# A three-layer cross- and self-attention block with experts on 8 cores: a fixed order of steps, experts by row halves, fillers in TensorE's gaps, byte patterns, maxima in one part, held loads

## The chip, the cores and the metric

The kernel runs on the 8 NeuronCores of one Trainium2 chip, the same program on each, with no exchange between them. Two cores share one batch element of four; each computes its own half of the 512 rows at the end. The metric is the device time in microseconds of the slowest core. Engines are named TensorE (PE), VectorE (DVE), ScalarE (ACT), GpSimd (POOL) and SyncE (SP); each works off its own list of instructions in order, and semaphores tie the lists together.

## The reference

Three attention layers follow each other, then a layer of experts. x is 4 x 512 x 128, the context 4 x 154 x 128; 16 heads of 8 columns.

```python
x = L0(x, ctx, mask)                     # cross attention over 154 context rows, masked keys
x = layernorm(x + attn(x, x, x, causal)) # self attention over 512 rows
x = layernorm(x + attn(x, ctx, ctx))     # cross attention again
x = layernorm(x + moe(x))

# attn: softmax(q @ k.T / sqrt(8)) @ v per head, then @ wo + bo
# moe: w = softmax(x @ rw + rb); top 2 of 8 experts, softmax of the two weights
#      out = sum_e share[:, e] * (gelu(x @ w1[e] + b1[e]) @ w2[e] + b2[e]),  w1[e]: 128 x 512
```

## The kernel before

Work is cut into six **units** of rows: units 0 and 1 are layer 0 (256 rows each, since the core needs all 512 rows as keys of layer 1), units 2 and 3 layer 1 and units 4 and 5 layer 2 (128 rows each). Each unit has four **groups** of four heads. A unit's life is a list of **steps**, each a tuple that every engine looks up for its own part:

- `proj`, `q stack`, `k stack`, `v`: projections on TensorE; ScalarE and VectorE keep them in two parts (a rounded one and the rest), and products with 0/1 tables (`select`) spread four heads over four strips of 32 partitions.
- `a` (scores with rows on partitions), VectorE's negated maximum into `neg_max`; `cut` (VectorE cuts the maximum in two parts in `max_parts`); `max` (TensorE transposes it, VectorE adds it to `q_stack`); `b` (scores again, keys on partitions), ScalarE's exponential into `probs`; `av` (times the values, 32 columns at a time, one chunk of keys per step).
- `o`, `turn`, `turn back`, `y`, `norm`: the result is copied, transposed, divided by its sum, transposed back, multiplied by wo, added to the rows and normalised; `norm` transposes the new rows, and ScalarE keeps them as `x_t`.
- `logits`, `top two`, `share`: the router; `h`, `out`: an expert's two products with a gelu on ScalarE between them.

PSUM has two banks for `a`, two for `b`, two for `av` and two **job banks** for all other steps, taken in turn: a step that takes a job bank waits until the one two jobs earlier has been emptied.

The order of all steps is made by `schedule()`, a list scheduler with costs (`work_of`), ranks (`UNIT_RANK`, `STAGE_RANK`, `END_RANK`) and times at which loads are supposed to be in (`LOADED`). It takes at each turn a step that could start soonest, and among those within `SLACK` the one of lowest rank. Experts are in 44 work items: experts 0 and 1 for each 128 rows apart (`EARLY = 2`), those between for 256 rows at once, the last apart again. Only the eight items of the first 128 rows of experts 0 and 1 may stand before unit 5's `norm`. The order ends in a loop:

```python
    for i in range(early, len(WORK)):
        ahead = range(i, i + LEAD + 1) if i == early else range(i + LEAD, min(i + LEAD + 1, len(WORK)))
        order += [("h", k) for k in ahead] + [("out", i)]
```

SyncE issues the loads; GpSimd the two of the experts' weights. VectorE casts the causal masks behind the low part of unit 1's queries (L842, L843). Eight products with zeros warm TensorE up at the start.

## Time and profile before

| | us |
|---|---|
| median of 3 runs (174.13 to 175.24) | 175.07 |
| the profiled execution | 174.73 |
| its span on core 5, the slowest | 172.6 |
| TensorE busy in the span | 150.2 (87%) |
| VectorE busy | 100.4 (58%) |
| ScalarE busy | 84.6 (49%) |
| GpSimd busy | 31.9 (18%) |

The span goes from the first to the last instruction of a core. Matmuls are pipelined and their ends are modelled, so TensorE's busy share is not its share at full rate. Rows of the timeline merge neighbours of one kind: start, duration, engine, line, what it writes and reads, the count, and in brackets the engine's idle time just before with what ended it.

### The profile page before, as it was taken

Reading aid. Unit: us, or ns where it says so; the run is one execution under the profiler, and the core shown is the slowest. Engines: PE = TensorE matmul, PEld = TensorE weight load, DVE = VectorE, ACT = ScalarE, POOL = GpSimd, SP = SyncE. Lnnn points to the kernel's source line nnn. Section 1 sums busy time; section 2 is a strip of 40 time slices with the busy share of each in tenths; the row PEclk is TensorE's granted clock in tenths of the full one; section 3 lists DMA queues with packets and bytes.
Section 4 is the critical chain, followed back from the end, with each engine's and each line's share of the span. In section 5 each row is a group of like instructions: output and inputs, shape, how many; then the busy total and the mean of one; then the engine's idle time right before and its main releaser. Section 6 shows DMA issues by size and latency. Waiting matters only on the chain.

```text
span 172.6 us, 3330 instructions; the slowest of 8 cores (166.1 to 172.6 us)
## 1 busy us (share of the span) xinstructions
PE 150.2 (87%) x1198; PEld 112.3 (65%) x1198; DVE 100.4 (58%) x329; ACT 84.6 (49%) x191; POOL 31.9 (18%) x46
## 2 busy tenths in 40 slices
PE   7597398999788975979999999988999989999990
PEld 2275285566465644857778776654766869998980
DVE  6966587488764988267884405744831644421244
ACT  3445147545486552592444752552245447554540
POOL 8942830000300023000000120030034134000002
PEclk9999569999999999699999999999755699999998
DMA  3477599900000000000000000000000000000001
GB/s 78 136 166 248 130 291 286 271 21 4 2 0 0 4 0 0 2 0 4 0 0 4 0 4 0 4 0 0 0 4 2 0 2 4 0 0 0 4 0 30
DMA packets 3633, 7.33 MB, mean 42 GB/s; under 512 B 665, under 2 KB 2082, under 8 KB 3618
## 3 DMA queue, kind: packets, MB, share of 16 engines
q0 software_dynamic: 1056, 4.19, 8.6%
q1 hardware_dynamic: 2416, 2.90, 6.2%
q8 instruction: 10, 0.16, 0.4%
q10 hardware_dynamic: 146, 0.02, 0.1%
q14 instruction: 5, 0.04, 0.1%
HBM read 6.99 MB, written 0.13 MB: 41 GB/s over the span
## 4 chain that ended last, share of the span: by engine, by line
PE 64%; DVE 11%; DMA 9%; ACT 7%; issue 4%; SPq 2%; POOL 1%; POOLq 0%; DVEq 0%; ACTq 0%
PE bank L1176 11%; PE bank L1156 10%; PE bank L1239 9%; PE bank L1115 8%; PE bank L1256 8%; DMA masks<-in_masks 6%; PE bank L1065 3%; DMA consts<-in_consts 3%; PE bank L1159 2%; PE bank L1133 2%; PE bank L1122 2%; PE bank L1205 2%; DVE k_self L850 2%; ACT probs L660 2%; PE bank L1051 2%
## 5 line engine op out<-in xcount | busy, mean ns | idle before, releaser
L660 ACT ACTIVATE probs<-bank 128x512 f32<-128x512 f32 (+1 forms) x64 | 33.2, 531 | 36.3 <-PE bank L1159 17.3
L864 DVE TENSOR_REDUCE neg_max<-bank 128x2 f32<-128x320 f32 (+3 forms) x64 | 37.2, 618 | 14.3 <-PE bank L1115 11.9
L693 ACT ACTIVATE probs<-bank,cols 128x128 f32<-128x128 f32 (+1 forms) x44 | 17.9, 415 | 13.2 <-PE bank L1239 12.7
L1239 PE MATMUL bank<-x_t,w 128*128 128x128 f32 (+1 forms) x88 | 21.9, 340 | 0.0
L1256 PE MATMUL bank<-w,probs 128*128 128x128 f32 x128 | 21.3, 281 | 0.0
L1256 PEld LDWEIGHTS bank<-w,probs 128*128 128x128 f32 x128 | 19.4, 196 | 1.2 <-ACT probs L693 0.2
L1115 PE MATMUL bank<-k_ctx,q_stack 128*128 128x480 f32 (+2 forms) x48 | 15.6, 387 | 3.7 <-DVE neg_max L864 3.4
L745 POOL TENSOR_TENSOR rstd<-var_eps,minus_half 128x1 f32<-128x1 f32 (+1 forms) x6 | 3.6, 604 | 82.0 <-DVE var_eps L928 82.0
L1176 PE MATMUL bank<-probs,v_ctx 128*32 128x256 f32 (+1 forms) x256 | 18.0, 371 | 0.7 <-ACT probs L660 0.7
L1156 PE MATMUL bank<-q_stack,k_self 128*128 128x128 f32 x96 | 16.3, 292 | 1.2 <-DVE q_stack L887 1.2
L1156 PEld LDWEIGHTS bank<-q_stack,k_self 128*128 128x128 f32 x96 | 13.9, 200 | 2.5 <-DVE q_stack L887 1.5
L1239 PEld LDWEIGHTS bank<-x_t,w 128*128 128x128 f32 x88 | 13.9, 202 | 1.1 <-issue 0.8
L1156 PE MATMUL bank<-q_stack,k_ctx 128*128 128x256 f32 (+1 forms) x64 | 14.0, 326 | 0.6 <-ACT probs L660 0.5
L1115 PEld LDWEIGHTS bank<-k_ctx,q_stack 128*128 128x128 f32 x48 | 8.8, 205 | 7.8 <-DVE neg_max L864 4.2
L1156 PEld LDWEIGHTS bank<-q_stack,k_ctx 128*128 128x128 f32 x64 | 10.3, 216 | 4.0 <-DVE q_stack L887 2.0
L1004 DVE SCALAR_TENSOR_TENSOR acc<-bank,share,acc 128x128 f32<-128x128 f32 x14 | 4.4, 347 | 14.0 <-PE bank L1256 13.8
L1115 PE MATMUL bank<-k_self,q_stack 128*128 128x512 f32 x24 | 11.1, 481 | 0.2 <-DVE neg_max L864 0.2
L887 DVE TENSOR_TENSOR q_stack<-bank,q_stack 128x128 fp32r<-128x128 f32 (+1 forms) x24 | 7.9, 329 | 5.7 <-PE bank L1133 5.6
L1065 PE MATMUL bank<-q_parts,select_q 128*128 128x128 f32 (+1 forms) x48 | 8.8, 327 | 2.1 <-DVE q_parts L829 1.4
L1065 PEld LDWEIGHTS bank<-q_parts,select_q 128*128 128x128 f32 x48 | 7.5, 227 | 3.8 <-issue 2.1
L1159 PE MATMUL bank<-causal,ident 128*128 128x256 bf16 x32 | 9.5, 298 | 0.0
L620 ACT ACTIVATE q_stack<-bank,consts 128x512 fp32r<-128x512 f32 x8 | 5.5, 688 | 8.0 <-PE bank L1065 7.9
(134 smaller groups left out, 234.3 us busy)
## 6 DMA issues: line engine op xcount, KB each, us to landing
w<-in_e_w POOLq DMA_DIRECT2D x2, 2048.0 KB, 14.3
rows<-in_rows SPq DMA_DIRECT2D x1, 704.0 KB, 8.9
w<-in_w SPq DMA_DIRECT2D x1, 512.0 KB, 9.6
consts<-in_consts SPq DMA_DIRECT2D x1, 327.0 KB, 5.1
w<-in_w SPq DMA_DIRECT2D x2, 128.0 KB, 2.9
x_t<-in_x_t SPq DMA_DIRECT2D x2, 128.0 KB, 4.5
x<-in_x SPq DMA_DIRECT2D x1, 256.0 KB, 6.7
masks<-in_masks SPq DMA_DIRECT2D x1, 256.0 KB, 9.9
```

What stands on the lines that cost most here:

```text
L620: act.activation(q_stack[u][:, width(n) * part:width(n) * (part + 1), :], src, ACT.Identity, bias=one_q)\
L660: act.activation(probs[slot % PROB_SLOTS][:, at:at + wide], bank[B_BANKS[nth_b[step[1:]] % 2]][:, 0:wide], ACT.Exp, scale=SCALE).then_inc( ...
L693: act.activation(hidden[:, i % RING, rows_of], bank[H_BANKS[i % len(H_BANKS)]][:, rows_of], ACT.Gelu, bias=cols[:, 5 * NL + n:5 * NL + n + ...
L864: dve.tensor_reduce(to, src, AX.X, ALU.max, negate=True).then_inc(done["a_taken"], 1)
L887: dve.tensor_tensor(q, job(step)[:, 0:ROWS[u]], q.bitcast(F32), ALU.add).then_inc(done["max_added"], 1)
L1065: last = pe.matmul(to, select[what, half][:, g, :], p[:, half, :], start=i == 0 and half == 0, stop=half == 1 and not masked, skip_group_c ...
L1115: last = pe.matmul(dst[:, at:at + heads * nk], q_stack[u][:, g, t * P:(t + 1) * P], key_rows(u)[:, g, j:j + heads, 0:nk], start=at == 0, s ...
L1156: last = pe.matmul(to, key_rows(u)[:, g, j, c * P:(c + 1) * P], q_stack[u][:, g, :], start=i == 0 and c == 0, stop=not masked, skip_group_ ...
L1159: last = pe.matmul(dst[:, (i + 1) * wide - 2 * P:(i + 1) * wide], ident16[:, :], causal[:, 2 * P:], start=False, stop=True, skip_group_che ...
L1176: last = pe.matmul(bank[AV_BANKS[u % 2]][strip(j), m * nq:(m + 1) * nq], v_of(u, c)[:, GH * g + j, :], slot[:, at:at + nq], start=g == 0 a ...
L1239: pe.matmul(bank[H_BANKS[i % len(H_BANKS)]][:, rows_of], w1[:, n // FC, (n % FC) * P:(n % FC + 1) * P], x_t[NL][:, rows_of], start=True, s ...
L1256: last = pe.matmul(bank[out_bank(e, t)][:, t * P:(t + 1) * P], hidden[:, i % RING, t * P:(t + 1) * P], w2[:, n, :], start=c == 0 and t == ...
```

## The change

- **Order.** `schedule()`, its costs and ranks are gone. The order of 311 steps stands as a text, `ORDER_TEXT`. The groups of a unit no longer come in their natural order; `av` is one step per group, with all its chunks of keys, and uses one bank (4).
- **Experts by row halves.** A step `("h", t, e)` makes all four products of expert e for 128 rows t into one job bank, with four gelus; `("out", t, e)` the four second products. All eight experts of the first 128 rows come ahead of unit 5's `norm`. Their results are parked in bank 5, four at a time, and added by steps `acc`. The hidden rows lie in `hidden_own` and in v_self's place.
- **Zeros in gaps.** Steps `spin.n.m` run n products of zeros of 512 columns into bank 5: 24 in all, beside 6 at the start instead of 8.
- **Byte patterns.** The 0/1 tables come as bytes (64 KB), the identity by itself, small columns with `cols`.
- **Maxima in one part.** `cut` is gone. VectorE writes the maximum, rounded, into one of seven slots, which TensorE transposes.
- **Loads.** First the context's rows with wk, the patterns, then the first 256 query rows with wq; SyncE waits for these before it issues all others, the experts' weights last among them.
- GpSimd sets most zeros, casts the masks and the identity for them; VectorE no longer does. The context's scores are 154 columns wide instead of 160.

```diff
-EARLY = 2
-LEAD = 5
-WARM_UP = 8
+WARM_UP = 6
...
-A_BANKS, B_BANKS, AV_BANKS, JOB_BANKS = (0, 1), (2, 3), (4, 5), (6, 7)
-H_BANKS, OUT_BANKS, B2_BANK = (0, 1, 2), (4, 3, 5, 6), 7
+A_BANKS, B_BANKS, AV_BANK, JOB_BANKS = (0, 1), (2, 3), 4, (6, 7)
+EARLY_OUT_BANK, PARK, SPIN_BANK = 5, 4, 5
+OUT_BANKS = (0, 1, 2, 3, 4, 5)
 PROB_SLOTS = 3
-CUT_SLOTS = 2
+MAX_SLOTS = 7
...
-ORDER = schedule()
+ORDER_TEXT = """
+proj.k.ctx0 spin.4.7 k_stack.ctx0.0 proj.q.0 spin.3.18 k_stack.ctx0.1 q_stack.0.0 spin.2.24 proj.q.1 v.ctx0 a.0.0.0
+a.0.1.0 q_stack.1.1 a.0.0.1 a.0.0.2 q_stack.0.1 a.0.1.2 max.0.0 a.0.1.1 spin.1.26 a.0.3.0 b.0.0.0 q_stack.1.0 a.0.2.0
...
+ORDER = [parse(token) for token in ORDER_TEXT.split()]
...
+                sp.dma_start(first[:, :], ins["first"]).then_inc(first_in, 16)
+                sp.dma_start(patterns[:, :], ins["patterns"]).then_inc(patterns_in, 16)
+                sp.dma_start(second[:, :], ins["second"]).then_inc(second_in, 16)
+                sp.wait_ge(second_in, 16)
+                sp.dma_start(x_rest[:, :], ins["x_rest"]).then_inc(x_late, 16)
+                sp.dma_start(third[:, :], ins["third"]).then_inc(third_in, 16)
+                sp.dma_start(ident[:, :], ins["ident"]).then_inc(ident_in, 16)
...
-                def cut_max(step):
...
+                def accumulate(step):
+
+                    _, t, e = step
+                    wait(dve, "out_ready", LAST_OUT[e // PARK] if t == 0 else ("out", t, e))
...
+                def spin(step):
+                    for _ in range(step[1]):
+                        pe.matmul(bank[SPIN_BANK][:, :], warm[:, 0:P], warm[:, :], start=True, stop=True, skip_group_check=True)
```

How the instructions move, at three places. First TensorE at the start, before: projections, the first key stack (k_parts, select_k), the first query stack, and the first scores (k_ctx, q_stack) in banks 0 and 1.

```order
L1276 MATMUL bank0<-warm 128x512 x7
L1051 MATMUL bank6<-ctx_t,w 128x160 [waits first_w,ctx_in]
L1051 MATMUL bank7<-x0_t,w 128x256 [waits first_w,x_in]
L1065 MATMUL bank6<-k_parts_ctx0,select_k0 128x160 [waits lo_done,key_masks,picked_k]
...
L1115 MATMUL bank0<-k_ctx,q_stack0 128x480 [waits k_kept_high,k_kept_low,q_stacked]
L1115 MATMUL bank1<-k_ctx,q_stack0 128x480
L1065 MATMUL bank7<-k_parts_ctx0,select_k0 128x160 [waits lo_done,key_masks,picked_k,q_stacked]
```

The same place after.

```order
L897 MATMUL bank6<-first 128x160 [waits first_in]
L1118 MATMUL bank5<-warm 128x512 x4
L911 MATMUL bank7<-k_parts_ctx0,select_k0 128x160 [waits key_masks,lo_done,picked_k]
...
L897 MATMUL bank6<-second 128x256 [waits lo_done,second_in]
L1118 MATMUL bank5<-warm 128x512 x3
...
L1118 MATMUL bank5<-warm 128x512 x2
L897 MATMUL bank7<-x_rest,second 128x256 [waits k_kept_low,k_kept_high,x_late,second_in]
L939 MATMUL bank6<-third,first 128x128 [waits q_stacked,third_in]
L939 MATMUL bank6<-third 128x128
L961 MATMUL bank0<-k_ctx,q_stack0 128x462 [waits k_kept_high,k_kept_low,q_stacked]
```

Nine fillers (warm) stand between the steps, and both key stacks, the second queries' projection and the values (third) are now ahead of the first score.

VectorE at the start, before: from the low part of unit 1's queries on.

```order
L829 SCALAR_TENSOR_TENSOR q_parts<-bank,cols,q_parts 128x256 [waits hi_done]
L842 CAST causal<-masks 128x512 [waits mask_in]
L843 CAST ident<-consts 128x128
L864 TENSOR_REDUCE neg_max<-bank 128x3 [waits a_ready]
L878 CAST max_parts<-neg_max 128x8 [waits max_cleared,a_taken]
L880 TENSOR_TENSOR max_parts<-neg_max,max_parts 128x8 [waits cut_step]
```

And after.

```order
L688 CAST ident_r<-ident 128x128 [waits ident_in]
L698 TENSOR_SCALAR k_ctx<-bank,cols 32x2x160 [waits cleared,k_stack_ready]
L698 TENSOR_SCALAR k_ctx<-bank,cols 32x2x160
L679 SCALAR_TENSOR_TENSOR q_parts<-bank,cols,q_parts 128x256 [waits hi_done]
L718 TENSOR_REDUCE neg_max<-bank 128x3 [waits max_cleared,a_ready]
L718 TENSOR_REDUCE neg_max<-bank 128x3 [waits a_ready] x2
L718 TENSOR_REDUCE neg_max<-bank 128x2 [waits a_ready] x2
L725 TENSOR_TENSOR q_stack<-bank,q_stack 128x256 [waits max_ready]
```

The wait for the masks and the two casts are gone from VectorE; a wait for the identity has come ahead of the second key stack, and five maxima stand ahead of the first addition to q_stack.

ScalarE before unit 5's rows are kept, before: L660 are exponentials, L693 gelus, L673 and L682 the steps `turn back` and `norm`.

```order
L660 ACTIVATE probs<-bank 128x128 [waits b_ready]
L693 ACT_TABLE_LOAD
L693 ACTIVATE probs<-bank,cols 128x128 [waits h_ready]
L666 COPY o_t<-bank 128x256 [waits av_done]
L693 ACTIVATE probs<-bank,cols 128x128 [waits h_ready] x2
L673 ACTIVATE o_back<-bank,cols 128x128 [waits back_ready]
L693 ACTIVATE probs<-bank,cols 128x128 [waits h_ready] x3
L693 ACTIVATE probs<-bank,cols 128x128 [waits h_used,h_ready]
L682 ACTIVATE x_t<-bank,cols 128x128 [waits xt_ready]
```

And after: L539 are gelus, L503 exponentials.

```order
L539 ACTIVATE hidden_own<-bank,cols 128x128 [waits av_done,h_ready]
L539 ACTIVATE hidden_own<-bank,cols 128x128 x3
L503 ACT_TABLE_LOAD [waits av_done]
L503 ACTIVATE probs<-bank 128x512 [waits b_ready]
L503 ACTIVATE probs<-bank 128x512 [waits av_done,b_ready]
...
L539 ACT_TABLE_LOAD [waits av_done]
L539 ACTIVATE v_self<-bank,cols 128x128 [waits h_ready]
...
L509 COPY o_t<-bank 128x256 [waits av_done]
...
L525 ACTIVATE x_t<-bank,cols 128x128 [waits xt_ready]
```

Sixteen gelus now come ahead of unit 5's exponentials and sixteen behind them, with a table load at each turn.

## Rows read from the trace of the kernel before

**Rows 1.** Spans and clocks of three of the cores.

```profile
core 0: 171.4 us, clock 0.897
...
core 2: 166.1 us, clock 0.944
...
core 5: 172.6 us, clock 0.926
```

**Rows 2.** Page: the chain that ended last, by engine.

```profile
PE 64%; DVE 11%; DMA 9%; ACT 7%; issue 4%; SPq 2%; POOL 1%; POOLq 0%; DVEq 0%; ACTq 0%
```

**Rows 3.** Busy time by stretch (us; columns PE, PEld, DVE, ACT, POOL, PEclk, DMA).

```profile
0.00:24.20 24.20, 16.72 (x58) 11.50 (x58) 17.44 (x48) 8.82 (x17) 16.08 (x18) 0.86 0.62 167
24.20:45.80 21.60, 20.00 (x175) 12.34 (x174) 16.19 (x50) 12.01 (x31) 0.73 (x1) 1.00 0.49 139
45.80:67.80 22.00, 17.68 (x127) 11.90 (x127) 16.26 (x57) 12.90 (x33) 2.77 (x7) 1.00 0.00 1
67.80:113.70 45.90, 43.63 (x449) 33.22 (x449) 26.77 (x77) 23.24 (x46) 2.93 (x6) 0.96 0.01 2
113.70:141.10 27.40, 25.34 (x198) 18.16 (x198) 12.53 (x55) 12.46 (x30) 5.86 (x10) 0.75 0.00 1
141.10:172.60 31.50, 26.84 (x194) 25.15 (x194) 11.17 (x45) 15.15 (x37) 3.49 (x5) 0.97 0.02 5
```

**Rows 4.** Timeline, 0 to 25 us.

```profile
3.37 6.93 POOL L706 MEMSET k_self<- 128x8192 f32 x1
...
7.29 0.67 DVE L818 TENSOR_TENSOR select_k<-consts 128x512 fp32r<-128x512 f32 x1
...
8.65 0.69 PE L1065 MATMUL bank<-k_parts_ctx,select_k 128*128 128x160 f32 x2 [1.78 <-ACT select_k L611]
...
19.01 0.43 DVE L842 CAST causal<-masks 128x512 bf16<-128x512 f32 x1 [2.12 <-DMA masks<-in_masks]
19.36 1.42 DVE L843 CAST ident<-consts 128x128 bf16<-128x128 f32 x1
...
20.85 0.77 PE L1115 MATMUL bank<-k_ctx,q_stack 128*128 128x480 f32 x1 [2.88 <-DVE neg_max L864]
...
21.04 1.14 DVE L880 TENSOR_TENSOR max_parts<-neg_max,max_parts 128x8 fp32r<-128x8 f32 x1
...
24.20 0.48 PE L1156 MATMUL bank<-q_stack,k_ctx 128*128 128x256 f32 x2
```

**Rows 5.** Page: DMA rate in 40 slices of 4.3 us, and two issues.

```profile
GB/s 78 136 166 248 130 291 286 271 21 4 2 0 0 4 0 0 2 0 4 0 0 4 0 4 0 4 0 0 0 4 2 0 2 4 0 0 0 4 0 30
...
consts<-in_consts SPq DMA_DIRECT2D x1, 327.0 KB, 5.1
...
ctx_t<-in_ctx_t SPq DMA_DIRECT2D x1, 128.0 KB, 2.7
```

**Rows 6.** Chain in order of time, four pieces (start us, us).

```profile
95.45 0.38 PE bank L1176 x8
...
98.62 0.57 PE bank L1176 x16
...
148.37 0.44 PE bank L1256 x4
148.81 0.43 PE bank L1239 x2
```

**Rows 7.** Timeline, 105 to 172 us.

```profile
113.00 0.17 DVE L880 TENSOR_TENSOR max_parts<-neg_max,max_parts 128x4 fp32r<-128x4 f32 x1
...
132.14 0.28 ACT L660 ACTIVATE probs<-bank 128x128 f32<-128x128 f32 x1 [0.73 <-PE bank L1149]
132.44 1.28 ACT L693 ACT_TABLE_LOAD   x1
...
142.11 2.72 ACT L693 ACTIVATE probs<-bank,cols 128x128 f32<-128x128 f32 x8 [0.80 <-PE bank L1239]
...
166.46 1.50 PE L1256 MATMUL bank<-w,probs 128*128 128x128 f32 x12
```

719 lines of the change are left out of this document (285 added, 434 removed).

## The prediction, made before the changed kernel was run

> **What bounds the kernel now.** I read the spans of the cores first [rows 1], then the chain that ended last [rows 2], then a table of the span cut where the program changes stage [rows 3], and only then the timeline at three places. The profiled core 5 took 172.6 us in an execution of 174.73 us, so 2.1 us lie around the span. All terms below are made against 172.6, and 2.1 us are added at the end; the median of the three runs, 175.07, is 0.3 us above the profiled execution, and I add that too. The cores do not agree: core 2 needs 166.1 us at a mean granted clock of 0.944, core 5 172.6 at 0.926, and core 0 had less clock still, 0.897 [rows 1]. The same work on another core can thus end 6 us sooner, so a part of the last core's time is bad luck with the clock.
>
> TensorE carries 64% of the chain [rows 2], the rest is spread over everything else. That is a kernel in which TensorE is the engine to feed, but which does not always feed it. The table by stage says where it starves [rows 3]. Up to the first exponentials (24.2 us) there are 58 matmuls in 24 us, though 16.72 us are shown as busy: the products there run long because they stand alone. From 24.2 to 45.8 TensorE is busy 20.0 of 21.6 us. From 45.8 to 67.8, where layer 0 hands over to layer 1, it is 17.7 of 22.0. From 67.8 to 113.7 it is 43.6 of 45.9, as good as full. From 113.7 (the transpose of unit 3's rows) to 141.1 (unit 5's rows are transposed and kept) it is shown busy, but at a granted clock of 0.75 in the mean, that is, half of this stretch at 1.2 GHz. The last 31.5 us are nearly pure expert products, which run without a gap, and an end of a few us.
>
> **The start.** Three things delay the first exponentials. The select tables wait for the constants: select_k begins at 7.29 and the first key stack at 8.65 [rows 4], because the 327 KB of constants land 5.1 us after their issue, as the fourth load in the queue, while a load of 128 KB takes 2.7 us [rows 5]. The change puts 64 KB of byte patterns second and holds all later loads until the first query rows are in. If the patterns land like a small load, select_k can begin near 4.5; two tables of 0.67 us, the mask row and the low part follow, and the key stack starts near 6.5 instead of 8.65: up to 2.1 us gained. Second, VectorE waits 2.12 us for the causal masks and then casts them and the identity, 0.43 and 1.42 us, with the maxima queued behind it; TensorE shows 2.88 us of idle time before its next score at 20.85 [rows 4]. The casts move to GpSimd. The maximum that began after them could begin about 2.6 us sooner. Third, the subtraction that cuts the first maximum took 1.14 us [rows 4] where it takes 0.17 elsewhere [rows 7]; with the copy before it 1.3 us are gone. Sum: 6.0 us. Against this stand new things in the way: the first score needs three held loads ahead of it in TensorE's order (x_rest, third, and through VectorE's cast the identity), and five maxima now stand ahead of the first max. The identity is issued sixth; with 2.7 us from issue to landing it is there before 10, when VectorE asks. So the bounds are 7.5 us (a quicker clock as well) and 2 us (the held loads eat all but the masks' wait). I take **−6**, since each part has its own row, and none of the held loads is as large as the 327 KB that they replace. First exponentials at about 18 instead of 24.2. GpSimd's zeros cost nothing there: 8192 columns took 6.93 us [rows 4], so the 2816 columns that now come ahead of the first maximum take about 2.4 us and are done by 7, and k_self's, now behind the tails, are done near 21, with the copies of the masks after them; the first self scores come after 50.
>
> **The middle, 24.2 to 113.7, 89.5 us.** What changes in TensorE's content: the attention-times-values products are no longer cut into chunks that stand between others. A lone chunk of 8 costs 0.38 us, but 16 cost 0.57, so a second chunk that follows at once costs 0.19 [rows 6]; the other 0.19 is paid at each change into these narrow products. The order of before has 44 such changes, that of after 21, some 17 of the saved ones before 113.7: −3.2 us. The rest of unit 4 (two and a half exponential items and five chunks) now comes ahead of unit 3's rows, +2 us here and −2 after. Five fillers of 512 columns stand in gaps; at half the rate of the 0.43 us that 256 fp32 columns in two instructions take [rows 6] they cost 0.2 each, +1 at most, and nothing in a real gap. VectorE loses the two cutting steps of 20 groups, 20 x 2 x 0.17 = 6.8 us of its 59 busy us here [rows 3, 7], and with them one handover in the path from maximum to exponential. The context's scores shrink from 160 to 154 columns, nothing that shows. So content alone gives about 0. What a better order can give is idle time. At the handover TensorE has 4.3 us without work in 22, and in the whole middle 89.5 − 81.3 = 8.2 us [rows 3]; behind "busy" hides more, since lone products are long. In the new order four exponential items of unit 2 come ahead of unit 1's transposed rows, where one stood before, and the projections of layer 2's keys have moved into the full stretch. I take half of the visible 8.2 us, and 1.4 us for the stretch at low clock (0.96 in 45.9 us [rows 3]): **−5.5**. Bounds: 0 (the order helps nothing) and −12 (all visible idle time and the chunk switches).
>
> **From unit 3's rows to the end, 58.9 us now.** The experts of the first 128 rows, all eight, now run before unit 5's rows exist; before, only two did. A product of 128 rows costs 0.22 us (0.44 for four instructions), one of 256 rows 0.43 [rows 6], so halving the rows costs TensorE nothing: 64 products, 14.1 us, per half. ScalarE took 2.72 us for eight gelus of 128 columns [rows 7], 0.34 each or 1.36 per expert, below TensorE's 0.88 + 0.88. Tail after unit 5's rows: 14.1 us of products; 2.3 us in which the two job banks make TensorE wait at the first experts (product, four gelus, then the next product into that bank; the router's logits stand in the same ring); and 4.7 us from the last product, 166.46 + 1.50, to the end of the span [rows 7]. That is 21.1 us for the 31.5 of now, −10.4. The price is paid ahead: 48 more products, 10.6 us, have to go between 113.7 and 141.1. Following the new order by hand (unit 3's rows, unit 4's end and projection for unit 5: 6.7 us with fillers; six scores of unit 5 and four experts in: 5.6; gelus with a table load until the first exponential at 15; eight products between the exponentials until 22; four experts and unit 5's end at 32.7; rows kept at 33.6) gives 33.6 us for the 27.4 of now: +6.2. The sum is **−4.2**. That supposes the full clock. Now 13.7 us of this stretch run at 1.2 GHz (the missing quarter of 27.4 us is 6.9 us, twice that is the time); denser products may keep it up or not.
>
> The gelus now alternate with the exponentials, so ScalarE loads its tables three times instead of once, 1.28 us each [rows 7]: +2.6, of which I have put the one before the first exponential of unit 5 on the path and the others under products. The Trainium skill, page "ScalarE: Activation LUTs", section "What ACT_TABLE_LOAD costs", has each switch cost 1.28 us and about as much again in a drain, 2.66 in all. By that the two added switches would cost 5.3 us rather than 2.6 and the forecast would be 1.4 to 2.7 us higher. In the trace the load follows the last exponential, which ran from 132.14 to 132.42, at 132.44 [rows 7], so no such drain stands ahead of it.
>
> Gpsimd loses the two software DMAs of 2 MB, which now stand last in SyncE's queue. The weights are wanted only past 100 us, and all of the transfers were over by the ninth slice of 4.3 us, 39 us, in the trace of before [rows 5]; I cost it at nothing. If they were late, the price would be a wait before the first expert alone.
>
> **The sum.** 172.6 − 6.0 − 5.5 − 4.2 = 156.9 us of span, + 2.1 + 0.3 = **159.3 us**.
>
> **Rivals.** (a) The order gives nothing in the middle; only the start and the tail remain: 159.3 + 5.5 = 164.8 us. For it: from 67.8 to 113.7 TensorE is busy 95% already, and an order of fixed steps can't follow the real durations. Against it: the handover is not full. (b) The half clock stays on the slowest core between unit 3's and unit 5's rows. 10.6 us more of products at half rate and the chain around them: half of 13.7 us, up to 6 us: 165.3. For it: core 0's mean clock is lower than core 5's. Against: the fillers and the expert products stand just there. (c) The new order packs the middle well and the clock holds everywhere: −12 instead of −5.5, 152.8. Core 2's 166.1 with almost the same work at a clock of 0.944 speaks for half of that. (d) On the other side: the order slips. In-order engines with a list that interleaves the scores of one group, the maxima of another and the exponentials of a third expose the handover at each group, if one of them is later than the list supposed. One exposed handover is a maximum (0.67 us or more), its transpose and the addition, 1.3 us at worst; over the 24 groups 31 us. It decides from 15.7/24 = 0.65 us per group on; at 0.75 us the time would be 159.3 + 18 = 177.3, slower than before. Against it: seven slots for maxima now decouple the scores from the exponentials, where each score had before to run at most a few groups ahead too, so the slip would have to beat a looser coupling.
>
> **How the numbers follow.** The forecast with its own range (156 to 163) 0.45; (a) and (b), 163 to 169, together 0.27; (c), 150 to 156, 0.21; (d) 0.05; 0.02 for something between (b) and (d). The range that leaves two in ten out is 152 to 168.5. A measurement of this kernel tells 1% from no change, about 1.7 us: faster by more than that 0.93, within 0.02, slower 0.05.
>
> **What would show it.** Right: the first exponential of probs at 17 to 19 us, no wait of VectorE for masks; about 21 us from the last x_t to the end; two table loads between 105 and 130; a table by stage with the middle at 82 to 86 us. Wrong: VectorE waiting for the identity or TensorE for the held loads before 15 us; unit 5's rows later than 36 us after unit 3's; TensorE waiting for h's banks on ScalarE during the tail; a low granted clock between 100 and 135 us on the slowest core. What would make the forecast wrong is above all the middle, whose term is not a sum of rows but half of an idle time.

## The result, and the profile after

The changed kernel takes 152.04 us in the median of four executions, beside 175.16 us for the kernel before on the same chip; the ratio is 0.8663, with a 95% interval from 0.8565 to 0.8761. One of the four (162.31 us) had four cores at a granted clock of 0.90 to 0.94; such executions are left out of the ratios here and below, while the medians include them. The profiled execution took 152.06 us, its slowest core, core 6, 150.3.

Spans and clocks of four cores, to be read beside [rows 1]:

```profile
core 0: 147.7 us, clock 1.000
...
core 3: 149.2 us, clock 0.985
...
core 6: 150.3 us, clock 0.977
core 7: 148.7 us, clock 0.997
```

The clock that [rows 1] shows at 0.90 to 0.94 is at 0.98 to 1.00 everywhere, and the cores now lie within 2.6 us of each other. The same table by stage as [rows 3], cut at the same events (first exponential product; rows of units 0, 1 and 3 transposed; unit 5's rows kept):

```profile
0.00:18.80 18.80, 15.55 (x61) 10.62 (x62) 10.05 (x38) 9.65 (x26) 14.63 (x23) 0.82 0.67 158
18.80:39.90 21.10, 20.28 (x190) 14.52 (x189) 15.93 (x52) 13.39 (x35) 5.38 (x8) 1.00 0.63 185
39.90:57.90 18.00, 17.22 (x133) 12.31 (x133) 13.37 (x35) 11.52 (x23) 2.76 (x7) 1.00 0.00 1
57.90:98.40 40.50, 39.65 (x487) 32.19 (x487) 25.22 (x59) 23.35 (x47) 2.94 (x6) 1.00 0.01 2
98.40:129.80 31.40, 28.61 (x259) 24.25 (x259) 14.12 (x54) 19.45 (x51) 5.84 (x10) 1.00 0.01 1
129.80:150.30 20.50, 15.74 (x133) 15.13 (x133) 9.44 (x39) 8.79 (x32) 3.56 (x5) 1.00 0.03 8
```

Stage by stage, before less after: start 24.2 − 18.8 = 5.4; middle 89.5 − 79.6 = 9.9, of which 0.5, 4.0 and 5.4 in its three parts; ahead of unit 5's rows 27.4 − 31.4 = −4.0; tail 31.5 − 20.5 = 11.0. The sum is 22.3, the difference of the spans. In the middle TensorE is busy 77.15 of 79.6 us; it was 81.3 of 89.5. So it has 4.2 us less to do and stands idle 5.7 us less.

The chain that ended last, by engine, as in [rows 2]:

```profile
PE 58%; DVE 13%; issue 11%; ACT 7%; DMA 5%; POOL 3%; SPq 1%; POOLq 0%; DVEq 0%
```

The DMA's share has fallen from 9% to 5%. The start on core 6, in the timeline, as [rows 4]:

```profile
3.49 1.29 DVE L650 TENSOR_TENSOR select_k<-patterns,cols 128x512 fp32r<-128x512 uint8 x2 [1.80 <-DMA patterns<-in_patterns]
...
5.48 0.43 PE L911 MATMUL bank<-k_parts_ctx,select_k 128*128 128x160 f32 x2
...
6.00 0.33 SPq L414 DMA_DIRECT2D x_rest<-in_x_rest  x1
...
10.62 0.23 DVE L688 CAST ident_r<-ident 128x128 fp32r<-128x128 f32 x1 [1.49 <-DMA ident<-in_ident]
10.88 1.12 DVE L698 TENSOR_SCALAR k_ctx<-bank,cols 32x320 fp32r<-32x320 f32 x2
...
12.14 1.19 PE L897 MATMUL bank<-x_rest,second 128*128 128x256 f32 x2 [1.99 <-DVE k_ctx L698]
...
13.55 6.94 POOL L582 MEMSET k_self<- 128x8192 f32 x1
```

The tables start at 3.49 instead of 7.29, the key stack at 5.48 instead of 8.65. SyncE comes past its wait at 6.00. VectorE then waits 1.49 us for the held identity, and TensorE 1.99 us for VectorE. The first exponential product is at 18.81. Core 6 is the latest here: on the other cores that product comes at 16.3 to 17.8 us, as it came at 21.5 to 23.1 on the other cores of the kernel before, beside core 5's 24.20. So the start is about 5 us shorter on the others too. Last, ScalarE between unit 3's and unit 5's rows, as [rows 7]:

```profile
104.25 1.28 ACT L539 ACT_TABLE_LOAD   x1
105.54 2.17 ACT L539 ACTIVATE hidden_own<-bank,cols 128x128 f32<-128x128 f32 x8
108.80 2.17 ACT L539 ACTIVATE hidden_own<-bank,cols 128x128 f32<-128x128 f32 x8 [1.08 <-PE bank L1081]
110.99 1.28 ACT L503 ACT_TABLE_LOAD   x1
112.35 0.60 ACT L503 ACTIVATE probs<-bank 128x512 f32<-128x512 f32 x1
...
117.98 0.59 ACT L503 ACTIVATE probs<-bank 128x128 f32<-128x128 f32 x2 [0.19 <-PE bank L995]
118.58 1.28 ACT L539 ACT_TABLE_LOAD   x1
```

Three table loads where one stood. The second begins 0.02 us after the last gelu's end (108.80 + 2.17), the third 0.01 us after an exponential's: the price of a switch is the 1.28 us of its row.

### The profile page after: what moved, and what is told of

The parts are those of the page before. It is cut to its first block, busy times and chain, and to the rows that moved or that the text cites. A ratio compares the mean times of both kernels' runs of the same rounds, so it can differ in the third digit from the quotient of the medians.

```text
span 150.3 us, 3439 instructions; the slowest of 8 cores (147.7 to 150.3 us)
## 1 busy us (share of the span) xinstructions
PE 137.1 (91%) x1260; PEld 109.0 (73%) x1260; DVE 88.1 (59%) x276; ACT 86.2 (57%) x213; POOL 35.1 (23%) x56
## 4 chain that ended last, share of the span: by engine, by line
PE 58%; DVE 13%; issue 11%; ACT 7%; DMA 5%; POOL 3%; SPq 1%; POOLq 0%; DVEq 0%
PE bank L1002 11%; PE bank L961 9%; PE bank L1022 8%; PE bank L1081 6%; PE bank L911 5%; PE bank L1099 3%; DMA second<-in_second 3%; DMA ident<-in_ident 2%; PE bank L897 2%; PE bank L1005 2%; DVE neg_max L718 2%; PE bank L968 2%; POOL rstd L600 2%; ACT v_self L539 2%; DVE k_ctx L698 1%
## 5 line engine op out<-in xcount | busy, mean ns | idle before, releaser
L503 ACT ACTIVATE probs<-bank 128x512 f32<-128x512 f32 (+2 forms) x64 | 32.6, 530 | 24.5 <-PE bank L1005 13.2
L718 DVE TENSOR_REDUCE neg_max<-bank 128x2 fp32r<-128x308 f32 (+3 forms) x64 | 36.4, 595 | 14.8 <-PE bank L961 11.9
L1081 PE MATMUL bank<-x_t,w 128*128 128x128 f32 x128 | 16.8, 280 | 0.6 <-ACT x_t L525 0.5
L961 PE MATMUL bank<-k_ctx,q_stack 128*128 128x462 f32 (+2 forms) x48 | 14.6, 374 | 0.6 <-DVE neg_max L718 0.5
L539 ACT ACTIVATE hidden_own<-bank,cols 128x128 f32<-128x128 f32 x32 | 8.9, 372 | 5.0 <-PE bank L1081 5.0
L539 ACT ACTIVATE v_self<-bank,cols 128x128 f32<-128x128 f32 x32 | 9.0, 379 | 4.3 <-PE bank L1081 4.3
L1118 PE MATMUL bank<-warm 128*128 128x512 bf16 x30 | 10.2, 436 | 1.2 <-DVE warm L636 1.2
L961 PE MATMUL bank<-k_self,q_stack 128*128 128x512 f32 x24 | 11.1, 482 | 0.1
L1099 PE MATMUL bank<-w,hidden_own 128*128 128x128 f32 x64 | 8.5, 278 | 0.0
L1099 PE MATMUL bank<-w,v_self 128*128 128x128 f32 x64 | 8.2, 277 | 0.1
L1099 PEld LDWEIGHTS bank<-w,v_self 128*128 128x128 f32 x64 | 7.6, 192 | 0.3 <-ACT v_self L539 0.3
## 6 DMA issues: line engine op xcount, KB each, us to landing
w<-in_e_w SPq DMA_DIRECT2D x1, 2048.0 KB, 16.6
```

The lines of the kernel that those rows point to most:

```text
L503: act.activation(probs[slot % PROB_SLOTS][:, at:at + wide], bank[B_BANKS[nth_b[step[1:]] % 2]][:, 0:wide], ACT.Exp, scale=SCALE).then_inc( ...
L539: last = act.activation(hidden[e][:, c, :], job(step)[:, c * P:(c + 1) * P], ACT.Gelu, bias=cols[:, 5 * NL + n:5 * NL + n + 1])
L718: dve.tensor_reduce(to, src, AX.X, ALU.max, negate=True).then_inc(done["a_taken"], 1)
L961: last = pe.matmul(dst[:, at:at + heads * nk], q_stack[u][:, g, t * P:(t + 1) * P], key_rows(u)[:, g, j:j + heads, 0:nk], start=at == 0, s ...
L1081: last = pe.matmul(dst[:, c * P:(c + 1) * P], w1[:, e, c * P:(c + 1) * P], x_t[NL][:, P * t:P * (t + 1)], start=True, stop=True)
L1099: last = pe.matmul(out_at(t, e), hidden[e][:, c, :], w2[:, FC * e + c, :], start=c == 0, stop=c == FC - 1)
```

## The experiments

Each kernel is the changed one with one edit, unless its text says otherwise. "Ratio" is against the kernel before, timed beside it, with its 95% interval. All stage lengths are in one table at the end of this section.

**e1_no_fillers.** All 24 spin steps out of the order.

```diff
-proj.k.ctx0 spin.4.7 k_stack.ctx0.0 proj.q.0 spin.3.18 k_stack.ctx0.1 ...
+proj.k.ctx0 k_stack.ctx0.0 proj.q.0 k_stack.ctx0.1 ...
```

> The changed kernel without its 24 fillers in the order (the 6 products of zeros at the very start stay). Clock theory: the fillers are what holds TensorE at the full clock; without them the granted clock falls again in the start, around the rows of unit 1 and around those of units 3 and 4, mean clock 0.93 to 0.95 on the slowest core, and the time goes from 152.0 to 156 to 160 us. Order theory: the steps themselves are dense enough, the fillers stand in gaps where they cost and give nothing: 151 to 153 us, clock above 0.97.

153.96 us, ratio 0.8797 [0.8761, 0.8832]. The three stages of the middle don't change; the one behind them has 2 us more on every core, and its clock falls (core 6; columns as above):

```profile
97.80:130.80 33.00, 29.38 (x252) 25.89 (x252) 13.78 (x54) 19.26 (x51) 5.54 (x9) 0.90 0.00 1
```

So the fillers gain about 2 us in that stage. The start has a second gain, which the row of core 6 in the table below hides: without fillers the first exponential product comes at 17.0 to 18.5 us on the eight cores, in e4, which keeps the fillers, at 15.6 to 16.4. The same four products of the first query stack, on core 1 of e1 and on core 1 of e4:

```profile
10.30 1.22 PE L911 MATMUL bank<-q_parts,select_q 128*128 128x256 f32 x4
```

```profile
8.97 0.74 PE L912 MATMUL bank<-q_parts,select_q 128*128 128x256 f32 x4
```

They last 1.22 us instead of 0.74, as TensorE's products do at its lower level, although the clock column shows 1.00 for the start of this core. So the start's fillers gain something too, 1 to 2 us between these two runs; the start of the changed kernel itself varies from 15.5 to 18.8 us (i0 below).

**e2_before_fillers.** The kernel before with the 24 fillers at the places that answer to them.

```diff
+                    for _ in range(FILL.get(step, 0)):
+                        pe.matmul(bank[5][:, :], warm[:, 0:P], warm[:, :], start=True, stop=True, skip_group_check=True)
```

> The kernel before with 24 fillers of its own (512 columns of zeros into bank 5 while it is free) at the start, around unit 1's turn and around unit 4's: clock theory: its mean clock rises from 0.90 to 0.97 or more, the stretch between unit 3's and unit 5's rows shrinks by 4 us, the whole from 175 to 168 to 171 us. Order theory: the clock is a small matter, 173 to 176 us. If the fillers only delay the steps behind them: 176 to 178 us.

173.46 us, ratio 0.989 [0.9778, 1.0003]: the whole is not told from no change. The stage from unit 3's to unit 5's rows did shrink, as the clock theory had it: it takes 23.5 us on core 0, at a granted clock of 1.00, and as long on the seven others. In the kernel before, six cores have about 27 us at 0.74 there, and two have 1.00 without any filler. The stage on one of these, core 2 of the kernel before:

```profile
111.00:134.10 23.10, 20.14 (x196) 14.09 (x197) 12.50 (x55) 11.72 (x28) 5.43 (x9) 1.00 0.01 1
```

So the low clock cost the slowest core of the kernel before some 4 us in this stage. On core 0 of e2, its slowest, the fillers don't shorten the time before it: its start has 25.3 us and its middle 91.0, beside 24.2 and 89.5.

**e3_old_order.** The attention's steps up to unit 4's norm in the order of before, without cut, with each group's av where its last chunk stood, two av banks and no fillers; then the new order's rest.

```diff
-A_BANKS, B_BANKS, AV_BANK, JOB_BANKS = (0, 1), (2, 3), 4, (6, 7)
+A_BANKS, B_BANKS, AV_BANK, JOB_BANKS = (0, 1), (2, 3), (4, 5, 4, 5, 4, 4), (6, 7)
...
+proj.k.ctx0 proj.q.0 k_stack.ctx0.0 q_stack.0.0 q_stack.0.1 a.0.0.0 a.0.0.1 k_stack.ctx0.1 proj.q.1 a.0.0.2
+a.0.1.0 q_stack.1.0 a.0.1.1 q_stack.1.1 a.0.1.2 max.0.0 a.0.2.0 v.ctx0 b.0.0.0 a.0.2.1 a.0.2.2 max.0.1 b.0.0.1
```

> The changed kernel with the attention steps up to unit 4's rows in the order of before (one av step per group where its last chunk stood, two av banks again for units 0 to 3, no cut steps, no fillers behind the start), the rest in the new order. Order theory: the searched order is worth most of the middle's 9.9 us: 160 to 164 us. Clock theory: the order as such gives 2 us or less, the rest is the clock: 154 us with a full clock, up to 160 with a low one; which of the two it is the clock of the run shows, since the middle (first exponential to unit 3's rows) then takes under 82 us on cores at full clock.

183.29 us, ratio 1.0491 [1.0428, 1.0554]. Part of this is my splice: the stage from unit 3's to unit 5's rows has 40.6 to 48.4 us, where unit 5's steps of the two orders meet. What counts is the middle, by stage on core 3:

```profile
21.50:43.50 22.00, 19.45 (x176) 12.72 (x175) 14.35 (x37) 12.00 (x31) 6.79 (x7) 1.00 0.45 134
43.50:65.50 22.00, 17.37 (x128) 12.02 (x128) 15.29 (x50) 12.77 (x33) 2.80 (x8) 1.00 0.00 1
65.50:110.70 45.20, 41.29 (x442) 33.42 (x442) 24.11 (x57) 23.19 (x46) 2.92 (x6) 0.96 0.01 1
sum 89.20, PE 78.11 PEld 58.16 DVE 53.75 ACT 47.96 POOL 12.50; mean PE 26.04 PEld 19.39 DVE 17.92 ACT 15.99 POOL 4.17
```

TensorE's busy time has fallen from 81.3 to 78.1 us, its idle time has risen from 8.2 to 11.1, and the middle is as long as before; on the eight cores it is 89 to 93 us. In this order the saved work turns into waits. It is not the order of before in all points, since each group's products with the values were moved to the place of the last chunk; i2 below shows that this matters.

**e4_experts_late.** Of the first rows only experts 0 and 1 stay ahead of unit 5's norm; the other six come behind it.

```diff
-... norm.4 a.5.3.0 a.5.2.0 h.0.2 h.0.1 a.5.2.1 a.5.0.0 a.5.1.0 a.5.0.1 h.0.3 ...
+... norm.4 a.5.3.0 a.5.2.0 a.5.2.1 a.5.0.0 a.5.1.0 a.5.0.1 a.5.1.1 max.5.0 ...
```

> The changed kernel with only experts 0 and 1 of the first 128 rows ahead of unit 5's rows, as before the change, and the other six behind them. By my term of the sum (tail -10.4, price ahead +6.2) the time rises by about 4 us, to 156: the stretch from unit 3's rows to unit 5's loses 6 of its 30.9 us and the tail gains 10.6 on its 21. Rival: the products only move, 152 us, because the stretch ahead was full; other rival: they filled gaps alone, +9 us, 161.

163.9 us, ratio 0.9369 [0.9309, 0.9428]. The tail grows by 12 us, and the stage ahead doesn't shrink (31.1 to 32.9 us for 30.9). Core 0, that stage:

```profile
95.80:126.90 31.10, 24.27 (x166) 18.18 (x167) 11.98 (x48) 9.75 (x25) 5.48 (x9) 0.78 0.01 1
```

93 fewer matmuls, and the granted clock is 0.78 instead of 1.00 (0.69 to 0.78 on the eight cores). So in this order the six experts ahead of unit 5's rows add nothing to the stage: without them TensorE falls to its lower level for a part of it, with them it is at its upper level, 2.4 GHz. How much of their time stands in waits and how much the clock gives back, this run can't tell apart. At a clock of 1.00 and with two experts ahead the order of before took 23.1 us (above), so against a stage at full clock they are not free.

**f1_masks_on_vector.** The casts of the masks and of ident16 back on VectorE.

```diff
-                pool.tensor_copy(causal[:, :], masks[:, :]).then_inc(masks_ready, 1)
-                pool.tensor_copy(ident16[:, :], ident[:, :]).then_inc(masks_ready, 1)
...
+                    if step == ("proj", "q", 1):
+                        dve.wait_ge(mask_in, 16)
+                        dve.tensor_copy(causal[:, :], masks[:, :]).then_inc(masks_ready, 1)
+                        dve.tensor_copy(ident16[:, :], ident[:, :]).then_inc(masks_ready, 1)
```

> The changed kernel with the casts of the masks and the identity back on VectorE behind the low part of unit 1's queries. My start term gave the masks' wait 2.6 us. Here the masks were issued at 7.8 and landed 6.2 us later, at 14.0, so VectorE, which comes there at 14.4, need not wait: +0.7 to +1.2 us by the two casts alone if they stand in the way of the first maximum, 0 if the first exponential waits for something else; +2.6 if the place itself was the cost.

159.95 us, ratio 0.9163 [0.909, 0.9237], all in the start, far more than was expected. VectorE and GpSimd on core 1:

```profile
13.41 6.93 POOL L582 MEMSET k_self<- 128x8192 f32 x1
...
14.37 6.24 DVE L687 CAST causal<-masks 128x512 bf16<-128x512 f32 x1 [0.67 <-DMA masks<-in_masks]
```

The cast of 0.43 us in [rows 4] lasts 6.24 us and ends about when GpSimd's zeros of k_self do. The wait for the masks was 0.67 us; the rest is this hold.

**f6_ident_later.** The rounding of the identity moved behind the low part of unit 1's queries.

```diff
+                    if step == ("proj", "q", 1):
                         dve.wait_ge(ident_in, 16)
                         dve.tensor_copy(ident_r[:, :], ident[:, :]).then_inc(exact_ready, 1)
```

> The changed kernel with VectorE's cast of the identity moved from behind unit 0's low part to behind unit 1's, where it no longer stands ahead of the second key stack. In the trace VectorE waited 1.49 us for the identity and TensorE 1.99 us for the keys. If that wait is on the path: first exponential 1.3 to 1.7 us earlier and 150 to 151 us in all. If the loads behind it (x_rest, third) or ScalarE end the wait instead: 152 us.

157.53 us, ratio 0.9035 [0.8937, 0.9132]: slower by 5.5 us. Core 6:

```profile
12.66 6.92 POOL L582 MEMSET k_self<- 128x8192 f32 x1
12.86 6.80 DVE L689 CAST ident_r<-ident 128x128 fp32r<-128x128 f32 x1
...
19.74 1.09 PE L962 MATMUL bank<-k_ctx,q_stack 128*128 128x462 f32 x3 [5.95 <-DVE neg_max L719]
```

A copy of 0.23 us lasts 6.80 and ends with the zeros; the maxima are queued behind it, and TensorE waits 5.95 us for them.

**f2_cut_back.** VectorE's two cutting steps behind each group's last maximum again, into scratch (their result isn't used: the transposed maximum is still the rounded one), and TensorE waits for them as before.

```diff
+                    if step == LAST_A[u, g]:
...
+                        dve.tensor_copy(cut_a[i % 4][:, 0:nt, :], m).then_inc(cut_step, 1)
+                        dve.wait_ge(cut_step, i + 1)
+                        dve.tensor_tensor(cut_b[i % 4][:, 0:nt, :], m, cut_a[i % 4][:, 0:nt, :], ALU.subtract).then_inc(cut_done, 1)
...
+                    pe.wait_ge(cut_done, by_cut.index((u, g)) + 1)
```

> The changed kernel with the two small VectorE steps of the cut put back behind each group's last maximum (a copy and a subtraction into scratch), and TensorE's transposition of the maximum waiting for them; the values used stay those of one part. If the one-part maximum is a good part of the middle's gain: +3 to +6 us (24 groups, two steps of 0.17 us and a handover of 0.2 each, where the chain runs through the maxima). If the order hides them, as the run with the old order suggests (its middle is as long as before although it has no cuts): +0 to +1.5 us.

162.75 us, ratio 0.9291 [0.9219, 0.9363]. The start has 3 us more (a held copy again), the middle 84.1 instead of 79.6, the next stage 0.9. The first part of the middle has a granted clock of 0.90 to 0.96 here; the two parts at 1.00 are 3.5 us longer, so at least that much is the cut. In the middle of core 4 TensorE's weight loads for the transposed maxima wait longer for VectorE than in the changed kernel (us in total, times, longest; f2, then the changed kernel):

```profile
PEld bank L992 <- DVE neg_max L723: 2.1, 4, 0.7
```

```profile
PEld bank L979 <- DVE neg_max L718: 0.5, 2, 0.3
```

**g1_before_new_order.** The kernel before with the new order of the attention's steps, each cut directly ahead of its max, each group's chunks together.

```diff
-ORDER = schedule()
+ORDER_TEXT = """
+proj.k.ctx0 k_stack.ctx0.0 proj.q.0 k_stack.ctx0.1 q_stack.0.0 proj.q.1 v.ctx0 a.0.0.0 a.0.1.0 q_stack.1.1
+a.0.0.1 a.0.0.2 q_stack.0.1 a.0.1.2 cut.0.0 max.0.0 a.0.1.1 a.0.3.0 b.0.0.0 q_stack.1.0 a.0.2.0 cut.0.1
```

> The kernel before, with its cuts, its loads, its masks on VectorE, its experts and no fillers, but with the attention steps in the new order (cuts just ahead of max, chunks of a group together, the first expert items at the end of unit 5 as there). Order theory: the middle (first exponential to unit 3's rows) takes 80 to 83 us instead of 89.5, and the whole 163 to 168 us, the start being late by the masks' wait, which now comes ahead of the first scores. If the order only works together with the other edits (seven slots for maxima, no cuts): middle 86 us or more and 172 us or more.

197.36 us (195.47 to 199.62), the cores of the profiled execution at a granted clock of 0.83 to 0.91; no ratio is given. The loss lies from 25 to 62 us: on core 1 TensorE waits for the cut maxima at 7 groups (the waits of its weight loads, then those of its products):

```profile
PEld bank L1176 <- DVE max_parts L923: 10.3, 7, 2.1
...
PE bank L1176 <- DVE max_parts L923: 8.4, 7, 1.9
```

The cut stands here behind later maxima in VectorE's list. That is my placing as much as the order, so the run says little of the order alone; j1 below asks it better.

**h1_ident_later_pieces, h2_cut_back_pieces.** f6 and f2 with k_self's zeros in 16 instructions.

```diff
-                pool.memset(k_self[:, :, :, :].bitcast(F32), 0.0).then_inc(cleared, 1)
+                for g in range(G):
+                    for h in range(GH):
+                        piece = pool.memset(k_self[:, g, h, :].bitcast(F32), 0.0)
+                piece.then_inc(cleared, 1)
```

> The kernel with VectorE's rounding of the identity moved behind the low part of unit 1's queries (as in the earlier run that came to 157.5 us), and GpSimd's zeros of k_self written in 16 instructions of 512 columns instead of one of 8192. Theory (VectorE's copy from SBUF to SBUF is held until the GpSimd instruction that runs ends): the copy is now held 0.45 us at most, the first exponential product comes at 17 to 19 us and the kernel takes 150.5 to 152.5 us; since VectorE no longer waits for the identity before it keeps the first keys, up to 1.5 us less than the changed kernel. Rival (what cost the 5.5 us was the later place of the rounding in VectorE's list, or GpSimd being busy at all): the copy takes 6 us or the maxima come late, 156 to 158 us.

> The changed kernel with the two VectorE steps that cut the maximum put back behind each group's last maximum (into scratch; TensorE waits for them as it did before), and the zeros of k_self in 16 instructions. The same with one instruction of zeros took 162.75 us, of which about 3.3 us stood in the start, where one copy of 8 columns took 4.48 us. Theory: the start comes back to 17 to 19 us, and the rest stays, 5 us in the middle and 1 to 2.5 us behind it: 157.5 to 160 us, which is then the price of the cut in this order. Rival (the steps delay the start by their place alone): the start stays near 22 us, 162 to 163 us.

h1: 149.81 us, ratio 0.857 [0.8542, 0.8598]; its copy took 0.40 us on seven cores and 0.86 on one. h2: 163.42 us, ratio 0.9336 [0.9301, 0.9371], no better than f2. Core 1 of h2:

```profile
12.09 7.51 POOL L589 MEMSET k_self<- 128x512 f32 x16
...
14.56 5.07 DVE L731 COPY cut_a<-neg_max 128x8 f32<-128x8 f32 x1
```

The copy of 8 columns waited through the 11 pieces that were left and ended with the last of them. In h1 the copy came 0.2 us after the first piece had begun, and slipped in before the second; what decides between the two is open. So pieces alone don't protect VectorE, and my theory that each instruction's end lets it in did not hold.

**h3_no_hold.** SyncE's wait out: all loads issued at once, in the same order.

```diff
-                sp.wait_ge(second_in, 16)
```

> The changed kernel without SyncE's wait for the first query rows: all loads are issued at once in the same order. Theory (the later loads, over 4 MB with the experts' weights, take the DMA engines from the first three): the first query rows with wq land 1 to 4 us later, the first exponential product follows, 153 to 156 us. Rival (the order of issue alone does it): 151.5 to 152.5 us, or up to 1 us less since x_rest and the identity, for which VectorE waited 1.49 us, are issued sooner.

**h4_four_slots.** `MAX_SLOTS = 4` instead of 7.

> The changed kernel with four slots for maxima instead of seven, in the same order. Theory (the order opens four groups at once at most, the other slots are never what lets it run ahead): 151.5 to 152.5 us. Rival, as the prediction had it (the slots loosen the coupling between scores and exponentials): VectorE waits for the transposed maxima at several groups, 0.2 to 0.5 us each over 20 groups, 155 to 161 us.

h3: 150.28 us, ratio 0.8607 [0.857, 0.8645]. h4: 150.11 us, ratio 0.8601 [0.8571, 0.8631]. Both at or below the changed kernel, which raised the question of what it takes itself on that day:

**i0_changed_again.** The changed kernel, not edited.

> The changed kernel, not edited, timed on the chip beside the next three. Theory (the loads' hold, the fifth to seventh slot and the place of the identity's rounding are worth nothing, and the start's low clock made the first measurement): 150 to 150.8 us, as the three runs without them. Rival (one or the other costs 1 to 2 us): 151.7 to 152.3 us.

151.26 us (149.91 to 152.29), ratio 0.8649 [0.86, 0.8697]. On seven cores the start takes 15.5 to 16.6 us, on core 6 17.8; from there on every core goes through the same 131.5 us but for core 5's 1.5 us at low clock. The hold of the loads gains nothing that can be seen, and three of the seven slots give nothing: the intervals of h3, h4 and i0 overlap.

**i1_av_chunks.** One chunk of keys per place again, spread between the next steps: 40 changes into these products instead of 22.

```diff
+                    for j in range(GH):
+                        at = GH * wide if LAYER[u] != 1 and c == 1 else j * wide + c * nq
+                        pe.matmul(bank[AV_BANK][strip(j), m * nq:(m + 1) * nq], v_of(u, c)[:, GH * g + j, :],
+                                  slot[:, at:at + nq], start=g == 0 and c == 0, stop=False, skip_group_check=True)
```

> The changed kernel with the products with the values cut into one chunk of keys per place again and spread between the following steps: TensorE changes into them 40 times instead of 22, all else is as it was. Theory of the prediction (each change costs 0.19 us): 18 more make 3.4 us, 153.5 to 155.5 us. Rival (the change costs nothing as long as TensorE has another step ready, or even fills waits): within 1 us of the changed kernel, 149.5 to 152 us.

155.06 us, ratio 0.8892 [0.8853, 0.8932]: 3.8 us more than i0. Of the 18 added changes 15 lie in the middle, as many as the orders of before and after differ there (33 and 18). The middle is 4.3 us longer at an unchanged clock: 0.29 us per change. The 384 products with the values in the middle, in the changed kernel (one line) and here (two lines, core 4):

```profile
18.80:98.40 79.60, 17.63 (x384) 9.66 (x384) 1.00 0.17 50
```

```profile
16.10:100.00 83.90, 12.71 (x224) 4.92 (x224) 1.00 0.18 52
...
16.10:100.00 83.90, 10.05 (x160) 3.76 (x160) 1.00 0.18 52
```

**i2_old_order_cut.** e3 with the edit of f2.

> The earlier run with the old order of the attention (183.29 us, a middle of 89.2 to 91 us) with the two VectorE steps that cut the maxima put back. Theory (in the old order other work stands between a group's maximum and its transpose, and the steps' 0.35 us fit there; only the new order lays them open): the middle stays within 1.5 us of 90, and the time within 2 us of 183.3, apart from up to 4 us in the start if a copy meets GpSimd's zeros. Rival (the cut costs its 0.2 us per group whatever the order): the middle is 94 to 95 us, the time 188 to 190 us.

193.05 us, ratio 1.1003 [1.0914, 1.1091]. The middle on core 0 is 93.0 us, the shortest of its eight cores (e3's shortest: 89.2), the start 3.6 us longer by another held copy (4.02 us). A good part of the 9.8 us over e3 is lower clock. In the second and third part of the middle, where core 0 of i2 and core 3 of e3 have the same clock, the cut costs about 2 us; with the first part, which has the lower clock here, it is 3.8. Neither side was right: in the old order the cut costs 2 to 4 us of middle, not nothing and not 5.

This run also says what e3 is. It has the cut, as the kernel before has, and 17 fewer changes into the products with the values in its middle, and yet this middle is 3.5 us longer than the 89.5 of before, part of it by the lower clock. So moving each group's chunks to the place of the last one cost time in the old order, and in e3 that and the gain by the missing cut cancel.

**i3_ident_on_scalar.** The identity rounded on ScalarE, and no hold.

```diff
-                sp.wait_ge(second_in, 16)
...
+                    if step == ("proj", "q", 1):
+                        act.wait_ge(ident_in, 16)
+                        act.activation(ident_r[:, :], ident[:, :], ACT.Copy).then_inc(exact_ready, 1)
```

> The changed kernel with the identity rounded by ScalarE behind its part of unit 1's queries instead of by VectorE, and without SyncE's wait for the first query rows. Theory (ScalarE's copy doesn't meet GpSimd's zeros, and VectorE keeps the first keys without waiting for the identity): the copy takes under 0.4 us, the first exponential product comes at 15.3 to 16.5 us on every core, 149 to 150.2 us. Rival (the start is set by the loads of the first rows alone, or ScalarE's copy is held as VectorE's was): 150 to 150.8 us, or 156 us and above.

149.88 us (149.42 to 153.18), ratio 0.8587 [0.8542, 0.8631]. The start is 15.4 to 16.4 us on all cores. The copy takes 0.30 us, but it doesn't meet the zeros, on core 0 as on the others:

```profile
12.22 0.30 ACT L457 ACTIVATE ident_r<-ident 128x128 fp32r<-128x128 f32 x1
12.55 6.94 POOL L584 MEMSET k_self<- 128x8192 f32 x1
```

It ends 0.03 us before they begin, so the run doesn't show what would have become of it beside them. With h1 this is the quickest version: 1.4 us under i0 in the median, though the intervals of i0 and i3 overlap.

**j1_cut_and_chunks.** f2 and i1 at once.

> The changed kernel with both at once: VectorE's two cutting steps and the products with the values in spread chunks. Theory (both are on TensorE's path and add up): the stages between the first exponential product and unit 3's rows take 88 to 89.5 us instead of 79.6, the start 22 (a copy held by GpSimd's zeros), in all 165.5 to 168 us. Rival (they hide each other, the order has slack for one of them): the middle takes 84 to 86 us, in all 161.5 to 164 us.

169.89 us, ratio 0.9607 [0.9539, 0.9675]. Core 6 has a granted clock of 0.81 in the third part of its middle; the seven other cores lie within 163.1 to 163.5 us. Core 0, the middle:

```profile
21.70:44.30 22.60, 21.62 (x181) 14.89 (x179) 18.08 (x66) 13.55 (x35) 1.71 (x4) 0.96 0.46 136
44.30:64.50 20.20, 18.43 (x140) 12.34 (x142) 14.28 (x41) 11.78 (x23) 2.77 (x7) 1.00 0.00 1
64.50:110.40 45.90, 43.33 (x484) 32.43 (x486) 28.37 (x77) 23.23 (x47) 2.94 (x6) 1.00 0.01 2
sum 88.70, PE 83.38 PEld 59.66 DVE 60.73 ACT 48.57 POOL 7.41; mean PE 27.79 PEld 19.89 DVE 20.25 ACT 16.19 POOL 2.47
```

79.6 + 4.5 (cut) + 4.3 (chunks) = 88.4; measured 88.7. The two add up in the middle; the time is above what was expected by the low clock of single cores.

All stages, one core of each run, in us. The last two are cut where x_t of unit 5 begins, 0.5 us before the prediction's mark.

| run, core | start | to unit 0's rows | to unit 1's | to unit 3's | to unit 5's | tail |
|---|---|---|---|---|---|---|
| before, 5 | 24.2 | 21.6 | 22.0 | 46.0 | 26.8 | 32.0 |
| changed, 6 | 18.8 | 21.1 | 18.0 | 40.5 | 30.9 | 21.0 |
| e1, 6 | 18.2 | 21.0 | 18.1 | 40.5 | 32.9 | 21.0 |
| e2, 0 | 25.3 | 21.7 | 22.4 | 46.9 | 23.5 | 32.0 |
| e3, 3 | 21.5 | 22.0 | 22.0 | 45.2 | 48.4 | 21.0 |
| e4, 0 | 16.2 | 21.0 | 18.1 | 40.5 | 31.1 | 33.0 |
| f1, 1 | 26.5 | 21.3 | 18.1 | 40.5 | 30.9 | 21.0 |
| f2, 0 | 22.0 | 22.1 | 19.1 | 42.9 | 31.8 | 20.9 |
| f6, 6 | 23.6 | 21.8 | 18.1 | 40.4 | 30.9 | 21.0 |
| g1, 1 | 25.3 | 36.5 | 22.7 | 45.9 | 32.9 | 32.0 |
| h1, 2 | 16.5 | 21.1 | 18.0 | 40.6 | 31.0 | 20.9 |
| h2, 0 | 22.0 | 22.4 | 19.1 | 42.9 | 31.8 | 20.9 |
| h3, 0 | 16.4 | 21.0 | 18.1 | 40.6 | 30.9 | 21.0 |
| h4, 2 | 16.5 | 21.1 | 18.0 | 40.5 | 30.9 | 21.0 |
| i0, 6 | 17.8 | 21.1 | 18.0 | 40.5 | 30.9 | 21.0 |
| i1, 4 | 16.1 | 21.6 | 19.2 | 43.1 | 31.1 | 20.9 |
| i2, 0 | 24.6 | 23.7 | 22.7 | 46.6 | 46.7 | 21.0 |
| i3, 0 | 16.1 | 21.0 | 18.1 | 40.5 | 30.9 | 21.0 |
| j1, 0 | 21.7 | 22.6 | 20.2 | 45.9 | 31.9 | 21.0 |

## Why the prediction was wrong, by its own steps

The forecast was 159.3 us with a range from 152; measured were 152.04, or by the ratio 0.8663 x 175.07 = 151.7. The direction and the signs of the terms were right. Of the 22.3 us that the span lost, the sum had 15.7: it missed 4.4 in the middle and 2.8 behind it, and had 0.6 too much in the start. Rival (c) has nearly the measured time, 152.8, but by other terms: it put −12 in the middle, where 9.9 were measured, and nothing more behind it.

**The start, −6.0, measured −5.4.** Right in size, and in part by luck. The tables came even earlier than supposed, at 3.49; no run puts the 327 KB of constants back, so their share is read from the rows alone. The other two reasons, the masks' wait (2.6 us) and the long subtraction (1.3 us), were rows of core 5. On the seven other cores of the kernel before VectorE waited 0 to 0.74 us for the masks and the first subtraction took 0.17 to 0.18, and yet their start has shrunk by about as much. What the sum left out at the start is TensorE's clock. On core 0 of the kernel before the four products of a query stack took 1.19 us from 10.00 us on, as at the lower level; in e4 they take 0.74. e1 shows that the start's fillers have a part in this.

The signs that the prediction called wrong did show, VectorE waiting for the identity and TensorE behind it, at 1.5 and 2.0 us on core 6. There the two projections behind the wait took 1.19 us, on core 1 of the changed kernel, which waited 0.63, they took 0.67: core 6 fell to the lower level and came last. h1 and i3, without this wait, have no start above 16.5 us, but h4, which has the wait, has none either, so the wait by itself costs little on most cores. With the casts back on VectorE the start loses 7.7 us, because they meet GpSimd's zeros. "GpSimd's zeros cost nothing there" holds only while VectorE has no copy in that stretch: what was put there cost 3 to 8 us (f1, f2, f6, h2).

**The middle, −5.5, measured −9.9.** This step failed, and in two of its terms. The cut was counted as 6.8 us of VectorE's time beside the path and one handover less, worth nothing; f2 and h2 put it at 4.5 to 4.8 us, of which 3.5 stand at full clock. The changes into the narrow products were 0.19 us each for some 17 of them, 3.2 us; there are 15, and i1 has 0.29 each, 4.3 us. Against them the sum set +2 us for unit 4's work and +1 for fillers, and with the cut at nothing it came to "content alone gives about 0". j1 shows what these two edits are: with both taken back the middle is 88.7 of the 89.5 us of before. The 5.5 us were ascribed instead to the order, as half of the idle time, and to the clock. In j1 the new order, with unit 4's work and seven fillers added, stands for 0.8 us of the gain; without these additions, whose 2 and up to 1 us are the prediction's own estimates, it would be some 3.

But the order can't be left out either: e3, with the new content, takes 89.2 us at best. e3 is not a clean test of it, since i2 shows two shifts in it that cancel. What is shown is the price of the two edits in the new order, 4.5 and 4.3 us, and that they add up; how the gain would divide if only the order of before were kept is open. The price of the cut does depend on the order it stands in: 3.5 us at full clock in the new one, about 2 in that of e3.

Rival (a), that the order gives nothing in the middle, is near to what j1 shows of the order and wrong about the time. Rival (d) named the exposed handover from maximum to exponential as the danger. It didn't come: TensorE is idle 2.5 us in the whole middle. The reason given, seven slots, isn't it, for four do as well (h4).

**From unit 3's rows to the end, −4.2, measured −7.0.** The tail was 21.1 by the sum and is 20.5. The stage ahead was 33.6 and is 31.4. The 33.6 were put together at full clock and with the fillers, and so were the 31.4 measured; what was too long is the walk through the order. The first exponential comes 13.95 us after unit 3's rows, for 15 in the walk, the last ends at 20.2, for 22. The gelus are a part: eight took 2.17 us, 0.27 each, where the sum had 0.34: an estimate of 1 us for the 16 ahead of the exponentials. The fillers were costed as time and bring time: without them the stage has 33.4 (e1: 32.9 in the table, and the 0.5 to the later mark), at a clock of 0.90. That this is near the forecast is chance, as the forecast supposed full clock.

A part of the 7.0 us is the clock that core 5 lost before: on cores 1 and 2 of the kernel before, at 1.00 in this stage, the stretch from unit 3's rows to the end is 3.9 us shorter, and some 3 are left of the gain. The six experts pulled ahead add nothing to the stage as it stands in the new order (e4), and they take 12 us out of the tail. The three table loads came as forecast. The Trainium skill, page "ScalarE: Activation LUTs", section "What ACT_TABLE_LOAD costs", would have each switch at 2.66 us with its drain; the rows above show 1.28 us and 0.02 us between the last activation and the load, so no drain shows here.

**Loads.** "I cost it at nothing" for the experts' weights behind all others: right, no wait of TensorE for them shows. The hold gains nothing (h3 against i0).

**Clock.** Rival (b) didn't happen: 1.00 where [rows 3] has 0.75. Without the fillers the stage has 0.90 (e1), without the six experts 0.69 to 0.78 (e4), so both have a part in holding it.
